# A copied window of q and k ahead of the scores, and an attention pipeline with a shorter lag, in the integer-softmax layer of a six-layer kernel

## The diff under test

The score matmuls no longer read `qk`, which holds all 1024 tokens, but `qkb`, a copy of one batch's 256 tokens for each of the six row groups of q and k. GpSimd fills it for batch 0 (six copies of 128x256 bf16) once the six casts are done, and the first scores of each row group wait for it; for batches 1 to 3 ScalarE fills it, a pair of copies every fourth step. `LAG` goes from 11 to 10. The remainder, the square and the exponential of a head each move one step earlier, so the loop has 60 steps instead of 62. The rings of `xi` and `qi` go from three buffers to two, that of `e2` from four to three.

```diff
+        qkb = ctx.sb("q_qkb", [P, 6, L], BF16)
...
-        xi = ctx.sb("q_xi", [P, 3, QT, L], F16)
-        qi = ctx.sb("q_qi", [P, 3, QT * L], F16)
-        e2 = ctx.sb("q_e2", [P, 4, QT, L], I16)
+        xi = ctx.sb("q_xi", [P, 2, QT, L], F16)
+        qi = ctx.sb("q_qi", [P, 2, QT * L], F16)
+        e2 = ctx.sb("q_e2", [P, 3, QT, L], I16)
...
-        LAG = 11
-        STEPS = HEADS + LAG + 3
+        LAG = 10
+        STEPS = HEADS + LAG + 2
...
+                def take_first(group):
+
+                    for o in (group, 3 + group):
+                        pool.tensor_copy(qkb[:, o, :], qk[:, o * T:o * T + L]).then_inc(taken_first, 1)
...
-                    if h >= 3:
-                        pool.wait_ge(rest, h - 2)
-                    pool.tensor_scalar(qi[:, h % 3, :], xi[:, h % 3, :, :].rearrange("p q k -> p (q k)"), kf[:, K_INV:K_INV + 1],
+                    if h >= 2:
+                        pool.wait_ge(rest, h - 1)
+                    pool.tensor_scalar(qi[:, h % 2, :], xi[:, h % 2, :, :].rearrange("p q k -> p (q k)"), kf[:, K_INV:K_INV + 1],
                                        kf[:, K_QB:K_QB + 1], ALU.mult, ALU.add).then_inc(quot, 1)
 
+                pool.wait_ge(qk_ready, 6)
+                for group in range(3):
+                    take_first(group)
                 def exponent(h):
                     pool.wait_ge(quot, h + 1)
-                    if h >= 4:
-                        pool.wait_ge(expd, (h - 3) * QT)
-                    pool.tensor_scalar(e2[:, h % 4, :, :].rearrange("p q k -> p (q k)"), qi[:, h % 3, :], -128.0,
+                    if h >= 3:
+                        pool.wait_ge(expd, (h - 2) * QT)
+                    pool.tensor_scalar(e2[:, h % 3, :, :].rearrange("p q k -> p (q k)"), qi[:, h % 2, :], -128.0,
                                        (127 - 2 + CENTRE) * 128.0, ALU.mult, ALU.add).then_inc(expo, 1)
 
...
-                    j, part = divmod(n - 9, GROUP)
-                    fresh = n >= 9 and part == 0 and j < HEADS // GROUP
+                    j, part = divmod(n - 8, GROUP)
+                    fresh = n >= 8 and part == 0 and j < HEADS // GROUP
                     if n + 1 < HEADS:
                         maximum(n + 1)
                     if fresh:
                         nearest(j)
-                    if 0 <= n - LAG - 2 < HEADS:
-                        take_turned(n - LAG - 2)
+                    if 0 <= n - LAG - 1 < HEADS:
+                        take_turned(n - LAG - 1)
                     if fresh:
                         above(j)
-                    if 0 <= n - 3 < HEADS:
-                        exponential(n - 3, 0)
+                    if 0 <= n - 2 < HEADS:
+                        exponential(n - 2, 0)
                     if n + 1 < HEADS:
                         from_clamp(n + 1)
                     if fresh:
                         factors(j)
-                    if 0 <= n - 3 < HEADS:
-                        exponential(n - 3, 1)
-                        if (n - 3) % GROUP == GROUP - 1:
-                            reciprocals((n - 3) // GROUP)
+                    if 0 <= n - 2 < HEADS:
+                        exponential(n - 2, 1)
+                        if (n - 2) % GROUP == GROUP - 1:
+                            reciprocals((n - 2) // GROUP)
                     if 2 <= n < 8:
                         operand(4 + n)
-                    if 8 <= n < 12:
-                        values(n - 8)
+                    if 7 <= n < 11:
+                        values(n - 7)
...
-                        act.wait_ge(rest, h - 2)
+                    if h >= 2:
+                        act.wait_ge(rest, h - 1)
                     for q in range(QT):
-                        act.activation(xi[:, h % 3, q, :], lt[:, h % LT, q, :], ACT.Relu, bias=off[:, h % 4, q:q + 1]).then_inc(diff, 1)
+                        act.activation(xi[:, h % 2, q, :], lt[:, h % LT, q, :], ACT.Relu, bias=off[:, h % 4, q:q + 1]).then_inc(diff, 1)
...
+                def take(b, group):
+                    for o in (group, 3 + group):
+                        act.activation(qkb[:, o, :], qk[:, b * L + o * T:b * L + o * T + L], ACT.Copy).then_inc(taken, 1)
...
-                    if 0 <= n - 3 < HEADS:
-                        squares(n - 3)
+                    if 0 <= n - 2 < HEADS:
+                        squares(n - 2)
                     if n < HEADS:
                         above_clamp(n)
                     if n + 2 < HEADS:
                         shift(n + 2)
-                    if n > LAG + NH and (n - LAG - 3) % NH == 0:
-                        take_sums((n - LAG - 3) // NH - 1)
+                    if n > LAG + NH and (n - LAG - 2) % NH == 0:
+                        take_sums((n - LAG - 2) // NH - 1)
...
+                    if n % HG == HG - 1 and n < HEADS - NH:
+                        act.wait_ge(scores, n + 1)
+                        act.wait_ge(qk_ready, 6 if n < NH else 12)
+                        take(n // NH + 1, n % NH // HG)
...
-                    b, group = h // NH, h % NH // HG
+                    group = h % NH // HG
                     if h < 2:
                         pe.wait_ge(evac, 6)
                     else:
                         pe.wait_ge(shifted, h - 1)
-                    if h % (2 * NH) == 0:
-                        pe.wait_ge(qk_ready, 6 * (h // (2 * NH) + 1))
+                    if h % HG == 0 and h < NH:
+                        pe.wait_ge(taken_first, 2 * group + 2)
+                    if h % HG == 0 and h >= NH:
+                        pe.wait_ge(taken, (h // NH - 1) * 6 + 2 * group + 2)
                     at = slice(32 * (h % HG), 32 * (h % HG) + HE)
                     for q in range(QT):
                         mm = pe.matmul(ps[:, h % 2, q * L:(q + 1) * L],
-                                       qk[at, group * T + b * L + q * P:group * T + b * L + (q + 1) * P],
-                                       qk[at, (3 + group) * T + b * L:(3 + group) * T + (b + 1) * L], start=True, stop=True)
+                                       qkb[at, group, q * P:(q + 1) * P], qkb[at, 3 + group, :], start=True, stop=True)
...
-                    if 0 <= n - 2 < HEADS:
-                        remainder(n - 2)
-                    if 0 <= n - LAG - 3 < HEADS:
-                        weighted(n - LAG - 3)
+                    if 0 <= n - 1 < HEADS:
+                        remainder(n - 1)
+                    if 0 <= n - LAG - 2 < HEADS:
+                        weighted(n - LAG - 2)
                     if n < 6:
                         project(6 + n)
-                    if 7 <= n < 11:
-                        project_values(n - 7)
+                    if 6 <= n < 10:
+                        project_values(n - 6)
```

More of the change, by code:

```diff
@@ L1187, in quantised_layer @@
             S("proj"), S("evac"), S("qk_ready"), S("v_proj"), S("v_steps"), S("v_ready"))
-        minus, unit = S("minus"), S("unit")
+        taken_first, taken, minus, unit = S("taken_first"), S("taken"), S("minus"), S("unit")
         ratio, prepared, in_stream, requanted = S("ratio"), S("prepared"), S("in_stream"), S("requanted")
@@ L1420, in exponential @@
                             v.wait_ge(prob, (e - NH + 1) * QT)
-                    v.scalar_tensor_tensor(ex[:, e % NH, q, :], ps[:, 5 + e % 2, q * L:(q + 1) * L], k(K_CI), e2[:, e % 4, q, :].bitcast(BF16),
+                    v.scalar_tensor_tensor(ex[:, e % NH, q, :], ps[:, 5 + e % 2, q * L:(q + 1) * L], k(K_CI), e2[:, e % 3, q, :].bitcast(BF16),
                                            ALU.add, ALU.mult, accum_out=sums[:, e % NH, q:q + 1]).then_inc(expd, 1)
@@ L1767, in remainder @@
                         pe.wait_ge(expd, (r - 1) * QT)
-                    pe.matmul(ps[:, 5 + r % 2, :], K["identh"][:, :], xi[:, r % 3, :, :].rearrange("p q k -> p (q k)"), start=True, stop=False)
-                    pe.matmul(ps[:, 5 + r % 2, :], XI[:, :], qi[:, r % 3, :], start=False, stop=True).then_inc(rest, 1)
+                    pe.matmul(ps[:, 5 + r % 2, :], K["identh"][:, :], xi[:, r % 2, :, :].rearrange("p q k -> p (q k)"), start=True, stop=False)
+                    pe.matmul(ps[:, 5 + r % 2, :], XI[:, :], qi[:, r % 2, :], start=False, stop=True).then_inc(rest, 1)
                 def weighted(e):
```

## The program it belongs to

```python
qkv = fq(jnp.einsum('bnc,dc->bnd', x_norm, fq(w_qkv, s_wqkv)) + b_qkv, s_qkv)
...
attn = fq(jnp.einsum('bhnd,bhmd->bhnm', q, k) * ATTN_SCALE, s_attn)
# int_softmax(attn, s_attn):
x_int = ste_round(attn / s)
x_int = x_int - jnp.max(x_int, axis=-1, keepdims=True)
x_int = jnp.maximum(x_int, EXP_N * x0_int)
q = ste_floor(x_int / x0_int)
r = x_int - x0_int * q
z = r + b_int
exp_int = ste_floor((z * z + c_int) * jnp.exp2(EXP_N - q))
factor = ste_floor(2.0 ** 32 / jnp.sum(exp_int, axis=-1, keepdims=True))
out_int = ste_floor(exp_int * factor / 2.0 ** (32 - OUT_BITS + 1))
...
x_attn = jnp.einsum('bhnm,bhmd->bhnd', attn, v)
```

## Where the time went without the edit

| | |
|---|---|
| median of 3 runs | 1016.17 us (1015.23 to 1016.98) |
| the profiled execution's own time | 1015.23 us |
| its span in the profile | 1013.4 us, 17864 instructions |
| granted TensorE clock, mean over the span | 0.878 |
| busy PE / PEld / DVE / ACT / POOL | 874.6 / 587.6 / 752.3 / 567.4 / 483.4 us |
| quotients of the 48 heads (GpSimd, L1242) | start from 402.8 to 526.3 us |

### One profiled run, no edit

The page is one execution under the profiler, slowest core; times in us unless marked ns, Lnnn a source line. Parts: engine busy times, 40 slices in busy tenths (PEclk is TensorE's granted clock), DMA queues, the critical chain, the costliest instruction groups (busy, mean ns, idle before and its releaser), DMA issues. The chain is left out here.

```text
span 1013.4 us, 17864 instructions
## 1 busy us (share of the span) xinstructions
PE 874.6 (86%) x6186; PEld 587.6 (58%) x6186; DVE 752.3 (74%) x1612; ACT 567.4 (56%) x989; POOL 483.4 (48%) x496
## 2 busy tenths in 40 slices
PE   8769999998598987878877779999999978767985
PEld 3323333334267982234445359898888945567985
DVE  6479999998467527898875776788888685583665
ACT  2765455431246645978863646776776256256662
POOL 0006666663305640798982005377777400034873
PEclk8879999999799988555568889999999978969997
DMA  5067676540300008400000192999995486203454
GB/s 143 1 174 190 153 174 173 152 124 5 90 1 1 2 1 254 30 1 1 1 2 1 38 236 87 260 265 262 267 262 160 136 214 146 63 25 110 168 209 163
DMA packets 73018, 120.19 MB, mean 119 GB/s; under 512 B 24704, under 2 KB 47632, under 8 KB 72928
## 3 DMA queue, kind: packets, MB, share of 16 engines
q1 hardware_dynamic: 68080, 108.85, 40.6%
q0 software_dynamic: 4848, 10.20, 3.0%
HBM read 90.83 MB, written 19.40 MB: 109 GB/s over the span
## 5 line engine op out<-in xcount | busy, mean ns | idle before, releaser
L464 POOL TENSOR_TENSOR hC<-hs,Cb 128x1024 f32<-128x1024 f32 x47 | 110.8, 2357 | 124.4 <-DVE hs L503 124.4
L503 DVE TENSOR_TENSOR_SCAN hs<-ps_l,dBu 128x1024 f32<-128x1024 f32 x48 | 109.9, 2290 | 2.8 <-ACT ps_l L595 1.2
L663 PE MATMUL ps_l<-hC,selT 128*96 128x512 f32 x192 | 93.3, 609 | 1.5 <-POOL hC L464 1.5
L595 ACT ACTIVATE ps_l<-d_sp,Am 128x1020 f32<-128x1020 f32 x48 | 53.5, 1115 | 71.5 <-DVE hs L503 71.3
L648 PE MATMUL ps_l<-du,sel 96*128 96x512 f32 x192 | 90.5, 593 | 1.4 <-DVE dBu L496 1.4
L2174 POOL DMA_INDIRECT scratch_y<-m_o,m_xg x42 | 69.0, 1643 | 9.6 <-issue 9.6
L787 POOL TENSOR_TENSOR n_Pl<-n_PT,n_Ph 128x352 f16<-128x352 f32 x48 | 40.8, 853 | 66.2 <-ACT n_Ph L915 48.7
L2237 DVE TENSOR_TENSOR m_h_lo<-m_h,m_h_hi 128x512 f16<-128x512 f32 x62 | 42.8, 691 | 35.2 <-POOL m_h_hi L2151 32.2
L2567 PE MATMUL ps_m<-m_wd_hi,m_h_hi 128*128 128x192 f16 x248 | 62.2, 251 | 5.4 <-DVE m_h_lo L2237 3.2
L2151 POOL CAST m_h_hi<-m_h 128x512 f16<-128x512 f32 x50 | 40.7, 814 | 53.8 <-DVE m_h L2226 53.7
L2813 POOL DMA_INDIRECT scratch_g<-g_U,g_slot x16 | 19.4, 1210 | 96.8 <-DVE g_who L2938 90.1
(11 more groups left out here) (573 smaller groups left out, 2911.1 us busy)
## 6 DMA issues: line engine op xcount, KB each, us to landing
d_sp<-scan_d SPq DMA_DIRECT2D x48, 512.0 KB, 4.6
m_sta<-in_m_ua SPq DMA_DIRECT2D x25, 512.0 KB, 4.4
m_stb<-in_m_ub SPq DMA_DIRECT2D x50, 256.0 KB, 5.6
m_std<-in_m_dn SPq DMA_DIRECT2D x25, 384.0 KB, 6.8
gw_dn_in<-gw_dn SPq DMA_DIRECT2D x10, 576.0 KB
scratch_x<-zero SPq DMA_DIRECT2D x1, 4416.0 KB, 16.5
m_xg<-scratch_x SPq DMA_DIRECT2D x21, 193.0 KB, 6.0
gw_dn_in<-in_g_dn SPq DMA_DIRECT2D x5, 576.0 KB, 10.0
```

Of the source, the lines that this page charges most:

```text
L464: pool.tensor_tensor(hC[:, n % 2, :], hs[:, n % 2, :], Cb[:, which(n), :], ALU.mult).then_inc(weighted, 1)
L503: v.tensor_tensor_scan(hs[:, n % 2, ::step], dA(n)[:, ::step], dBu[:, n % 2, ::step], 0.0, ALU.mult, ALU.add).then_inc(scanned, 1)
L595: act.activation(dst[:, :, o:o + L - 1], d_sp[:, n % NSP, :].rearrange("p (b t) -> p b t", t=L)[:, :, o:o + L - 1], ACT.Exp, scale=Am[:, c ...
L663: mm = pe.matmul(ps[0:DI, 6 + half, :], selT[:, n % NG, :], hC[:, n % 2, half * BANK:(half + 1) * BANK], start=(n == STEPS), stop=(m == ST ...
```

## A guess before measuring

GpSimd was taken to set the pace from the first weighing on, ScalarE before it. Terms +0.6, +0.9, +1.6 (+3.1 us), tail -1.1 and -0.9, TensorE delays +0.5 sum to +1.6 us: 1017.8 us, range 1014.2 to 1021.2 us.

## Timing with the edit

Run time went up by 0.64%.

The changed kernel took 1024.68 us (median of 20 runs, 1018.37 to 1032.5), the kernel before beside it 1017.79 us (1011.66 to 1024.91, 20 runs). The ratio is 1.0064 with a 95% interval of 1.0042 to 1.0088: slower by 6.5 us (4.3 to 9.0), or 0.6%. A second comparison on another chip (10 runs against 29) gave 1.0058 (1.0025 to 1.0092). The forecast was 1017.8 us, no clear change, with 1021.2 us as the upper end.

A forecast was written before the change was run, and what follows sets the result against it.

The forecast's parts named there:

- GpSimd sets the pace, and a shorter lag takes nothing from it: From the first weighing on, GpSimd was taken as busy 27.01 of 30 us, 2.73 us a step, unrelieved by a shorter lag.
- The unweighed step that becomes a weighed one: One step ahead of the first weighing goes from 2.12 us to a weighed step of 2.7 us, +0.6 us.
- The copies: New work up to the last quotient: +0.9 us on GpSimd and +1.6 us on ScalarE, later copies hidden.
- Two GpSimd copies ahead of the first score: The first score, already waiting for the casts, also waits for two GpSimd copies, +0.9 us.
- The two pairs of ScalarE's copies ahead of the first weighing: Two of nine copy pairs fall where ScalarE sets the pace, 0.8 us each, +1.6 us.
- The seven later pairs: ScalarE's copy pairs after the first weighing should hide behind GpSimd.
- TensorE passes its delays on: The remainder waits for a quotient just made, so TensorE passes on f32 projection delays with less slack, +0.5 us.
- the tail gives back 2.0 us: Behind the last quotient, one weighing less gives -1.1 us; the earlier last remainder and products behind it give -0.9 us.
- the stop of 0.94 us: In the tail, the last head's factors would no longer hold GpSimd for 0.94 us, its remainder being issued a step earlier.
- the stalled loop: Tighter loop with ScalarE's copies stalls GpSimd about 0.1 us in each of 37 steps, 1021 us; chance of slower 0.39.
- The 1013.5 us named for a faster kernel: Needs the tail to close up by two whole steps with the copies hidden; chance of faster 0.15.

## Looking back

### Why the prediction was wrong

**The outcome.** The changed kernel is 6.5 us slower (ratio 1.0064, 1.0042 to 1.0088). The main cause is the longer way from the first cast of q and k to the last quotient: 133.36 to 134.42 us in three executions, against 129.39 to 129.72 us in three of the kernel before, 4.3 us more on average. With only the copies added to the kernel before it was 131.26 us, with only the shorter pipeline (the changed kernel with the scores read from the uncopied q and k) 132.45 and 132.49 us, so about 1.7 us come from the copies and 2.9 us from the pipeline (the two together a little less). The tail behind the last quotient, which had been forecast to give 2.0 us back, gave 0.2 us (29.94 us before, 29.71 us after). The two sum to 4.1 us. The rest lies in the unchanged code, 0.5 us ahead of the first cast and 2.9 us behind the layer's first gelu, where executions of the changed kernel differ by 4.7 us among themselves. The granted clock there was 0.91, 0.94 and 0.93 in the changed kernel and 0.93 in all three executions of before, so the clock alone doesn't account for it. Its cause stays open. Nor do the times of whole runs show the two parts: with the copies alone the ratio was 1.0026 (0.9998 to 1.0054), with the shorter pipeline alone 1.0011 and 1.0016 (0.9985 to 1.0037 and 0.9988 to 1.0043). All three contain 1. The shares are those of the traces.

**GpSimd sets the pace, and a shorter lag takes nothing from it: right.** In the changed kernel's timeline the weighing, the exponent and the quotient follow each other without a wait but for the stalls below, about 2.6 us a step, as before:

```profile
466.77 0.62 POOL L1258 TENSOR_SCALAR q_e<-q_qi 128x512 int16<-128x512 f16 x1
467.37 0.76 POOL L1248 TENSOR_SCALAR q_qi<-q_xi,q_kf 128x512 f16<-128x512 f16 x1
468.23 1.05 POOL L1241 TENSOR_SCALAR q_pi<-q_ex,q_fac 128x256 f16<-128x256 f32 x2
```

The smaller rings show no wait of their own. The remainder that frees a buffer for a head's clamp and quotient is the one whose square ScalarE takes just ahead of that clamp, and from 428 us to the last quotient GpSimd idles only twice in the first trace, both times for a clamp (0.47 and 0.48 us).

**The unweighed step that becomes a weighed one, 0.6 us: right.** The step ahead of the first weighing, from the quotient of head 9 to that of head 10, takes 2.68 us (426.62 to 429.30) and not 2.12 us.

**The copies: right in kind, a little high.** Two GpSimd copies ahead of the first score were put at 0.9 us, and the first quotient came 0.82 us later against the casts. The two pairs of ScalarE's copies ahead of the first weighing cost 0.61 and 0.62 us (forecast 0.8 each). The seven later pairs were forecast to hide, and in the kernel with the copies alone they did: its last quotient was 1.87 us later than before, the one of head 8 2.24 us.

**Missed: the square that moves in front of a clamp, 1.03 us.** The forecast counted which operations are added and which steps change their kind, but not that at the start a square comes a step earlier. ScalarE sets the pace there, and it goes through its list in order. In the changed kernel's ScalarE timeline the first square (L1621) stands ahead of the third head's clamp (L1617), and the evacuation before it (L1598) waits for a projection that TensorE now issues behind a remainder which itself waits for a fresh quotient:

```profile
404.99 0.90 ACT L1617 ACTIVATE q_xi<-q_lt,q_off 128x256 f16<-128x256 int8 x2
405.79 0.67 ACT L1609 ACTIVATE q_lt<-ps_l,q_kf 128x512 int8<-128x512 f32 x1
406.80 0.78 ACT L1598 ACTIVATE q_qh<-ps_l,q_bqk,q_kf 128x512 int8<-128x512 f32 x1 [0.34 <-PE ps_l L1734]
407.48 0.65 ACT L1621 ACTIVATE ps_l<-ps_l,q_kf 128x512 f32<-128x512 f32 x1
408.05 0.90 ACT L1617 ACTIVATE q_xi<-q_lt,q_off 128x256 f16<-128x256 int8 x2
```

In the kernel before, the evacuation and the third clamp follow each other at once:

```profile
403.69 0.90 ACT L1608 ACTIVATE q_xi<-q_lt,q_off 128x256 f16<-128x256 int8 x2
...
405.06 0.77 ACT L1589 ACTIVATE q_qh<-ps_l,q_bqk,q_kf 128x512 int8<-128x512 f32 x1
405.72 0.91 ACT L1608 ACTIVATE q_xi<-q_lt,q_off 128x256 f16<-128x256 int8 x2
...
407.75 0.67 ACT L1612 ACTIVATE ps_l<-ps_l,q_kf 128x512 f32<-128x512 f32 x1
```

Here the square (L1612) comes behind that clamp. From the second to the third clamp it was 2.03 us (403.69 to 405.72) and is now 3.06 us (404.99 to 408.05). The square takes 0.57 us until the next operation starts; with the 0.34 us of waiting that is 0.91 of the 1.03 us. The kernel that had only the earlier remainder, square and exponential, with the lag, the rings and the scores as before, lost the same 1.03 us at the same head, so it is that move and neither the copies nor the lag.

**Mis-sized: TensorE passes its delays on, 0.5 us.** In the first trace it was 1.2 us net (from 3.32 us of loss at head 30 to 4.53 us at the last), in the two others 0.7 and 1.4 us, and the mechanism was the one named. The f32 matmuls of an output projection (four in the kernel, eight records in the trace) take 2.91 us at half clock. The next scores and the next remainder come behind them, then the square and the clamp, and GpSimd stands idle. The changed kernel's timeline of all engines:

```profile
482.69 2.45 PE L1816 MATMUL ps_l<-q_wp,q_OT 96*128 96x192 f32 x7
...
485.07 0.60 PE L1766 MATMUL ps_l<-q_qkb 16*128 16x256 bf16 x2
...
486.43 0.63 PE L1787 MATMUL ps_l<-q_qi,q_XI 128*128 128x512 f16 x1
...
487.10 0.66 ACT L1621 ACTIVATE ps_l<-ps_l,q_kf 128x512 f32<-128x512 f32 x1 [0.70 <-PE ps_l L1787]
...
487.69 0.89 ACT L1617 ACTIVATE q_xi<-q_lt,q_off 128x256 f16<-128x256 int8 x2
...
488.68 0.76 POOL L1248 TENSOR_SCALAR q_qi<-q_xi,q_kf 128x512 f16<-128x512 f16 x1 [0.47 <-ACT q_xi L1617]
489.53 1.41 POOL L1241 TENSOR_SCALAR q_pi<-q_ex,q_fac 128x256 f16<-128x256 f32 x2
```

The 0.47 us of idle time and the weighing pair of 1.41 instead of 1.05 us are the two stalls of this projection. Before, with a remainder whose quotient was a step old, GpSimd didn't wait for the clamp in the steady part at all, with 2.91 and 2.77 us for the matmuls of its two projections there. The stall needs the half clock too, which the forecast's term didn't consider: where the changed kernel was granted full clock at this projection, in its second execution, the matmuls took 1.55 us and nothing of the stall stayed, against 0.55 us in the two others. In the changed kernel with TensorE's transposes of the normalised rows one step earlier, the second projection ran at full clock, and 0.12 us stayed there and not 0.65 to 0.67 us.

**Failed: the tail gives back 2.0 us.** The forecast put the stop of 0.94 us in GpSimd's tail down to the factors of the last heads. The trace of before names a transposition of weighed probabilities (L1760), which itself waited for VectorE, and the factors (L1450) were written 0.62 us before the weighing went on at 534.39 us:

```profile
533.60 0.17 DVE L1450 TENSOR_TENSOR q_fac<-q_f,ps_l 128x12 f32<-128x12 f32 x1
...
533.63 0.59 PE L1760 MATMUL ps_l<-identh,q_pi 128*128 128x128 f16 x4 [1.70 <-DVE q_PT L1411]
```

The stop did go. GpSimd's part closed up, by more than forecast. Its last weighing ended 14.5 us behind the last quotient (545.83 less 531.31) and not 17.4 us, and the third output projection began 7.76 and not 10.42 us behind it. The gain was gone by the first gelu: the products behind it are TensorE's, and the clock stayed at half. Windows from the last quotient to the first gelu, the kernel before and then the changed one:

```profile
526.30:555.52 29.22, 22.18 (x169) 15.87 (x167) 17.52 (x62) 7.85 (x15) 12.26 (x25) 0.75 0.01 1
```

```profile
531.31:561.06 29.75, 25.11 (x155) 17.62 (x155) 17.30 (x61) 7.04 (x14) 11.04 (x23) 0.59 0.00 1
```

TensorE has fewer instructions left there and is busy 2.93 us longer. The same last transposes and output projection, before and after:

```profile
547.68 0.65 PE L1791 MATMUL ps_l<-ident,q_Os 128*96 128x128 f32 x4 [1.10 <-ACT q_Os L1617]
...
549.00 1.57 PE L1798 MATMUL ps_l<-q_wp,q_OT 96*128 96x192 f32 x8 [0.24 <-ACT q_OT L1621]
```

```profile
551.86 1.09 PE L1809 MATMUL ps_l<-ident,q_Os 128*96 128x128 f32 x4 [0.70 <-ACT q_Os L1626]
...
553.64 2.47 PE L1816 MATMUL ps_l<-q_wp,q_OT 96*128 96x192 f32 x8
```

At the first of them the changed kernel was still 0.83 us ahead (20.55 us behind the last quotient, before 21.38 us); at the gelu it was 0.53 us behind. In three executions of the changed kernel the clock came back 24.0 to 24.2 us behind the last quotient, in three of the kernel before after 14.6 to 15.9 us. That the clock is worth this much is shown by two executions of the kernel with the shorter pipeline alone: 27.55 us of tail at a mean clock of 0.71, 30.21 us at 0.58, with all other engines' work equal to 0.01 us. At a like clock the forecast gain was there: 27.55 us at 0.71, where the kernel before took 30.48 us at 0.70 and 30.11 us at 0.68. What failed is the term's silent assumption that the clock would be in the new tail what it was in the old. Why it comes back later isn't shown. A second part is the order of TensorE's list: three heads, not two, are now transposed between the output projection and the normalised rows. This accounts for the lead's shrinking from 2.66 us at the projection to 1.38 us at the rows (12.85 instead of 14.23 us). At the end of the tail little of it is seen: with the rows moved one step up the tail was 27.51 us at a clock of 0.72, and with the shorter pipeline alone and the rows not moved it was 27.55 us at 0.71.

**The forecast as a whole.** Its sum was +1.6 us. The one miss (1.0 us), the short count of the stalls (0.7 us) and the tail that didn't close (1.8 us) bring it to 5.1 us; less the 0.5 us by which the copies were set too high and the 0.4 us that the steps from head 10 to head 30 gave back, which no term had, it is 4.2 us, where the traces show 4.1 us on average. That each term closes so well is in part luck, as the stalls and the stretch ahead of the first quotient vary by some tenths between executions. The upper end of the range was the stalled loop at 1021 us. The ratio asks for 1022.7 us on the 1016.17 us that it started from, so 2 to 3 us of the miss lie outside the part that the sum was about. The 1013.5 us named for a faster kernel isn't added up there; two steps of 2.7 us less, with 0.6, 0.9 and 0.5 us more, give 1012.8 us.

### What to carry to other kernels

A shorter software pipeline doesn't only cut steps: operations that move up stand in front of others in the lists of engines that work in order. Count them in the fill, where another engine sets the pace than in the steady part. Slack in the lag is what keeps a periodic burst on a nearly full engine (here the f32 matmuls of an output projection every twelve heads, 2.91 us at half clock) away from the engine that sets the pace; with less slack it depends on the clock whether the burst gets through. A gain in a drain that ends in TensorE work counts only at the clock that TensorE will have there; take it from rows at both levels before it goes into the sum.

### What the runs showed of the hardware

TensorE was granted 0.50, which is 1.2 of 2.4 GHz, from 404 to 555 us in the first trace of the changed kernel, and in the 30 us from 460 us on it was busy for 27.26 us. The second trace of the same kernel has full clock for some 7 us in the middle (482 to 489 us). In the kernel before it rose for some 7 us near the end of the loop and fell again. Windows of 2 us, the kernel before:

```profile
512.00:514.00 2.00, 2.00 (x8) 1.76 (x6) 1.19 (x6) 0.94 (x3) 1.84 (x3) 0.53 0.02 4
514.00:516.00 2.00, 2.00 (x21) 1.14 (x20) 1.41 (x3) 1.44 (x3) 1.80 (x4) 1.00 0.00 0
...
518.00:520.00 2.00, 0.63 (x9) 0.30 (x5) 2.00 (x10) 2.00 (x5) 1.82 (x4) 1.00 0.00 0
520.00:522.00 2.00, 1.40 (x10) 0.76 (x10) 1.89 (x10) 1.79 (x5) 1.82 (x4) 0.67 0.01 4
```

It rose in a stretch without idle time (behind the f32 matmuls of an output projection) and fell behind one with 0.63 of 2 us busy. In the changed kernel TensorE had no idle time either in the same place, from 516 to 522 us, and stayed at half, as in this window:

```profile
518.00:520.00 2.00, 2.00 (x15) 1.01 (x13) 1.84 (x8) 1.30 (x4) 1.74 (x4) 0.50 0.00 0
```

The Trainium skill ("TensorE: Matmul & The Clock Gate", Part 1: The HAM clock gate) says that the level follows how busy the array has recently been. The rise and the fall in the kernel before agree with that; the half clock that stays through 516 to 522 us of the changed kernel doesn't by these rows, in which the ends of matmuls are modelled, and the granted 0.50 is what counts for the time.

The moment at which the clock comes back repeated in one kernel (24.0 to 24.2 us behind the last quotient in three executions of the changed one) and differed between executions of another (9.0 us, to stay up for 10 us, and 15.4 us, to fall again after 3 us, in the two of the shorter pipeline alone). Between these two the stretch of some 30 us differs by 2.7 us.

The loop can be very regular: from the first cast to the last quotient two executions of the shorter pipeline alone, on two chips, took 132.45 and 132.49 us. Three of the changed kernel took 133.36, 133.92 and 134.42 us. The first lacks the stall at the projection that it ran at full clock (0.55 us), and the last has steps longer by 0.01 to 0.02 us. A loss of 0.5 us can be read off at its head in such a trace, where the times of whole runs spread by 13 us, but one trace doesn't say whether it will be there in the next.
